# A transformer block with top-2 experts: results formed in place, loads and set-up reordered, upper rows scaled on ScalarE through four buffers

**Profiler page.** The page is one execution under the profiler, slowest core; times in us unless marked ns, Lnnn a source line. Parts: engine busy times, 40 slices in busy tenths (PEclk is TensorE's granted clock), DMA queues, the critical chain, the costliest instruction groups (busy, mean ns, idle before and its releaser), DMA issues.

```text
span 1321.1 us, 39601 instructions
## 1 busy us (share of the span) xinstructions
PE 1186.8 (90%) x14527; PEld 1096.3 (83%) x14528; DVE 844.6 (64%) x2298; ACT 441.5 (33%) x802; POOL 600.7 (45%) x714
## 2 busy tenths in 40 slices
PE   5989999999999999999996529999999999999960
PEld 3878888888888888888895529999999999999960
DVE  5677796988877978879787634443443344344447
ACT  2443443344434444344332222222222222222210
POOL 3444365457555563556544050060523515334763
PEclk9989999999999999999997759999999999999985
DMA  4410013030030220310302240131231321313438
GB/s 166 144 32 25 2 42 98 3 105 34 2 121 18 64 75 2 105 34 7 117 2 81 89 146 29 41 107 62 85 105 38 104 88 59 107 40 98 145 107 282
DMA packets 70272, 99.40 MB, mean 75 GB/s; under 512 B 6640, under 2 KB 62464, under 8 KB 68880
## 3 DMA queue, kind: packets, MB, share of 16 engines
q1 hardware_dynamic: 51488, 58.25, 13.8%
q0 software_dynamic: 8448, 30.16, 6.8%
q10 hardware_dynamic: 10224, 9.31, 2.1%
HBM read 60.94 MB, written 36.75 MB: 74 GB/s over the span
## 4 chain that ended last, share of the span: by engine, by line
PE 81%; DVE 6%; POOL 4%; issue 3%; DMA 3%; ACT 2%; SPq 1%; ACTq 0%; POOLq 0%; DVEq 0%
PE pA L968 11%; PE pM L1262 11%; PE pA L1244 10%; PE pA L985 10%; PE pS L1244 10%; PE pM L1099 7%; PE pY L1058 5%; PE pS L990 4%; PE pY L1273 4%; PE pM L1089 1%; DMA hT<-mod_rows 1%; POOL h L574 1%; POOL h L571 1%; PE pM L1224 1%; PE pM L1118 1%
## 5 line engine op out<-in xcount | busy, mean ns | idle before, releaser
L701 ACT ACTIVATE work<-pA 128x512 f32<-128x512 f32 x224 | 132.5, 596 | 243.3 <-PE pA L968 132.9
L968 PE MATMUL pA<-hT_h,big 128*128 128x512 f32 x512 | 170.5, 399 | 2.0 <-ACT work L701 1.1
L704 ACT ACTIVATE hT_h<-pY 128x768 fp32r<-128x768 f32 x71 | 57.6, 811 | 277.9 <-PE pY L1273 277.9
L1262 PE MATMUL pM<-big,hT_h 128*128 x781 | 147.0, 283 | 2.1 <-DVE hT_l L1755 2.0
L1244 PE MATMUL pA<-big,hC_h 128*128 x568 | 145.5, 338 | 1.1 <-DVE hC_l L1750 1.1
L1377 DVE STREAM_TRANSPOSE AT<-sm 32x256 f32<-32x256 f32 x256 | 111.2, 434 | 42.5 <-PE pY L1058 36.4
L1244 PE MATMUL pS<-big,hC_h 128*128 x568 | 137.3, 323 | 0.0
L1262 PEld LDWEIGHTS pM<-big,hT_h 128*128 128x128 f32 x781 | 124.3, 188 | 5.0 <-issue 4.9
L968 PEld LDWEIGHTS pA<-hT_h,big 128*128 128x128 f32 x512 | 96.0, 187 | 27.0 <-ACT work L701 1.9
L1262 PE MATMUL pM<-big,hT_l 128*128 x426 | 116.2, 280 | 0.0
L1755 DVE TENSOR_TENSOR hT_l<-pY,hT_h 128x768 fp32r<-128x768 f32 x71 | 68.0, 957 | 74.7 <-ACT hT_h L704 74.7
(11 more groups left out here) (230 smaller groups left out, 3008.6 us busy)
## 6 DMA issues: line engine op xcount, KB each, us to landing
expert_rows<-zrow SPq DMA_DIRECT2D x8, 1152.0 KB, 6.9
YT<-dispatched_rows SPq DMA_DIRECT2D x71, 128.0 KB, 2.1
expert_rows<-YT ACTq DMA_DIRECT2D x71, 128.0 KB, 1.7
work<-w POOLq DMA_DIRECT2D x6, 1408.0 KB, 7.4
x_sb<-x SPq DMA_DIRECT2D x8, 512.0 KB, 7.3
xr<-x SPq DMA_DIRECT2D x8, 512.0 KB, 7.9
rows<-mod_rows SPq DMA_DIRECT2D x8, 512.0 KB, 9.0
x_after_attention<-x SPq DMA_DIRECT2D x8, 512.0 KB, 3.2
```

Of the source, the lines that this page charges most:

```text
L701: nc.scalar.activation(dst, src, ACT.Copy).then_inc(s_pe, 1)
L704: nc.scalar.activation(dst, src, ACT.Copy).then_inc(s, 1)
L968: last = mm(pA[:, (KD + 7 * g + i) % 2, :], still, moving, start=(k == 0 and m == 0), stop=(k == KD - 1 and m == 2))
L1262: last = mm(pXY[:, 1, 0:D], still, moving, start=(c == 0 and m == 0), stop=(c == FC - 1 and m == 1))
```

**Timings so far.**

| | us |
|---|---|
| time, median of 3 | 1327.74 |
| the profiled execution, its own time | 1322.84 |
| span of the profiled execution | 1321.1 |
| TensorE (PE) busy | 1186.8 (90%) |
| VectorE (DVE) busy | 844.6 (64%) |
| GpSimd (POOL) busy | 600.7 (45%) |
| ScalarE (ACT) busy | 441.5 (33%) |
| stretch 80 to 660 us: PE busy | 563.53 of 580 |
| stretch 700 to 760 us: PE busy | 36.22 of 60 |
| stretch 760 to 1200 us: PE busy | 412.30 of 440 |
| stretch 1285 to 1321 us: DVE busy | 27.45 of 36, PE 0, DMA share 0.88 |
| two value projections of the chain (24 matmuls, L985) | 2.8 |

**Computes.**

```python
x = L0_attn_x                                   # 8 x 512 x 256, float32
sa, ca, ga, sb, cb, gb = six parts of silu(c) @ wmod     # ga, gb kept at least 0.25 from zero
h = _layernorm(x) * (1 + ca) + sa
x = x + ga * attention(h)                       # 16 heads of 64, blocks of 16 on pooled levels
h = _layernorm(x) * (1 + cb) + sb
scores = softmax(h @ router_w)                  # 8 experts
expert_weights, expert_idx = top_k(scores, 2)
y = (gelu(h @ w1[e]) * (h @ v1[e])) @ w2[e]     # inner width 704, for the two experts of a row
out = sum(expert_weights * y) + bias
return x + gb * out
```

**Patch.** Six edits are made together.

- At the start GpSimd clears its buffers after VectorE has normalised the first batch, and VectorE computes `siT` and `modT` ahead of its copies of constants.
- In `group0` one of the three value projections stands before the transposes of `h2` on TensorE, and one between the scores and the routing; ScalarE evacuates in that order.
- VectorE's tables no longer wait for the store of `x_after_attention`; that wait stands in `result_rows`.
- The rows of `gb` for all batches are loaded once, and the kept rows into a buffer for each batch (the first and the last share one), mostly between the first tiles instead of in the last stage.
- In the last stage ScalarE multiplies the upper rows by their gates, into four buffers; VectorE does three operations of a whole batch each.
- Results are formed in the buffers of the lower rows and stored from there.

```diff
-        xf = [xr[:, :, :], h2[:, :, :]]
-        of = YT[:, 4:8, :].rearrange("p (a b) (c n) -> p a (b c) n", a=2, c=2)
-        frow = hT[:, :, :].rearrange("p n (r d) -> p n r d", r=2)
+        xf = [xr[:, :, :], h2[:, :, :], x_sb[:, :, :]] + [
+            f32(YN_l[:, i:i + 2, :]).rearrange("p a (c n) -> p (a c) n", n=D) for i in (0, 2)] + [
+            hT[:, :, :].rearrange("p a (c n) -> p (a c) n", n=D),
+            work[:, 4 * TT * D:5 * TT * D].rearrange("p (t n) -> p t n", n=D), xr[:, :, :]]
+        scaled = [YT[:, i:i + 2, :].rearrange("p a (c n) -> p (a c) n", n=D) for i in (0, 2, 4, 6)]
+        frow = f32(YN_h[:, :, :]).rearrange("p a (c n) -> p (a c) n", n=D)
...
+            def load_kept(b):
+                sp.dma_start(xf[b],
+                             x2_dram[bass.ds(b * SEQ, SEQ), :].rearrange("(t p) d -> p t d", p=P)).then_inc(s_xf[b], 16)
             load_rows(0, 0)
             load_rows(1, 1)
-            with sp.Fori(0, RUN // 2 - 1) as pair:
+            for j in range(2, 14):
+                sp.wait_ge(s_tx, j - 1)
+                load_rows(j, j % 2)
+                if j == 3:
+                    sp.wait_ge(s_plan, 1)
+                    sp.wait_ge(s_x2st, 16 * BATCH)
+                    sp.dma_start(frow, rows_dram[:, 4, :].partition_broadcast(P)).then_inc(s_frow, 16)
+                if j > 3 and j % 2:
+                    load_kept((j - 5) // 2)
+            with sp.Fori(7, RUN // 2) as pair:
                 for n in range(2):
-                    sp.wait_ge(s_tx, pair * 2 + (n + 1))
-                    load_rows(pair * 2 + (n + 2), n)
+                    sp.wait_ge(s_tx, pair * 2 + (n - 1))
+                    load_rows(pair * 2 + n, n)
             sp.wait_ge(s_tx, RUN - 2)
             load_rows(RUN - 1, 0)
-            sp.wait_ge(s_plan, 1)
-            sp.wait_ge(s_x2st, 16 * BATCH)
-            def load_last(b, n):
-                sp.dma_start(xf[n],
-                             x2_dram[bass.ds(b * SEQ, SEQ), :].rearrange("(t p) d -> p t d", p=P)).then_inc(s_xf[n], 16)
-                sp.dma_start(frow[:, n, 0:1, :],
-                             rows_dram[bass.ds(b, 1), 4:5, :].rearrange("a r n -> (a r) n")
-                             .partition_broadcast(P)).then_inc(s_xf[n], 16)
-            def store_last(b, n):
+            load_kept(5)
+            sp.wait_ge(s_wl, 2 * EXPERTS)
+            load_kept(6)
+            for b in range(BATCH):
                 sp.wait_ge(s_f, b + 1)
+                if b == 0:
+                    load_kept(7)
                 sp.dma_start(out[bass.ds(b * SEQ, SEQ), :].rearrange("(t p) d -> p t d", p=P),
-                             of[:, n, :, :]).then_inc(s_out[n], 16)
-            load_last(0, 0)
-            load_last(1, 1)
-            with sp.Fori(0, BATCH // 2 - 1) as pair:
-                for n in range(2):
-                    store_last(pair * 2 + n, n)
-                    load_last(pair * 2 + (n + 2), n)
+                             y_low[b]).then_inc(s_out, 16)
             for n in range(2):
-                store_last(BATCH - 2 + n, n)
-            for n in range(2):
-                sp.wait_ge(s_out[n], 8 * BATCH)
+                sp.wait_ge(s_yst[n], 8 * (RUN + 1 - 2 * n))
+            sp.wait_ge(s_out, 16 * BATCH)
...
                 nc.gpsimd.tensor_tensor(r[:, :], r[:, :], halfneg[:, :], ALU.pow).then_inc(s_rs_, 1)
             rstd(0, mv1, rstd1, s_mv1, s_ve1, s_rs1)
+            pool.wait_ge(s_xn, 1)
             nc.gpsimd.memset(zrow[:, :], 0.0).then_inc(s_b0, 1)
             nc.gpsimd.memset(AT[:, :, :, :], 0.0).then_inc(s_b0, 1)
             nc.gpsimd.memset(MG[:, :, :, :], 0.0).then_inc(s_b0, 1)
...
                 if head(b):
                     act.wait_ge(s_hp, 8 * b + 8)
                     copy(hC_h[:, :, :], hC[:, :, :], s_hch)
+                if head(b):
+                    evac_v(b, 0, 0)
                 if late(b):
                     h2_copies(b - 2)
                 if head(b):
-                    evac_v(b, 0, 0)
                     both_exps(step, 0)
                     evac_v(b, 0, 1)
                     evac_v(b, 0, 2)
...
@@ -924,6 +932,15 @@
                 tile(pair * 2 + 1, 1, True)
             tile(RUN - 1, 0, False)
             store_rows(RUN - 1, 0)
+            for n in range(2):
+                act.wait_ge(s_yst[n], 8 * (RUN + 1 - 2 * n))
+            for b in range(BATCH):
+                act.wait_ge(s_yg[b], 16 * TT)
+                if b >= 4:
+                    act.wait_ge(s_fb, TT * (b - 3))
+                for t in range(TT):
+                    nc.scalar.activation(scaled[b % 4][:, t, :], y_high[b][:, t, :], ACT.Copy,
+                                         scale=gates[:, 1, b, t:t + 1]).then_inc(s_fa, 1)
...
             def group0(b):
                 if head(b):
                     heads_qk(b, 0)
+                if head(b):
+                    heads_v(b, 0, (0,))
                 if late(b):
                     transposed_h2(b - 2)
                 if head(b):
-                    heads_v(b, 0, (0,))
                     scores(b, 0)
+                    heads_v(b, 0, (1,))
                 if late(b):
                     route(b - 2)
                 if head(b):
-                    heads_v(b, 0, (1, 2))
+                    heads_v(b, 0, (2,))
...
             stats1(0)
             normalise1(0)
-            dve.wait_ge(s_cst, 48)
...
             dve.wait_ge(s_silu, 1)
             v.tensor_scalar(sil[:, :, :], sil[:, :, :], 1.0, None, ALU.add).then_inc(s_silu, 1)
             dve.wait_ge(s_silu, 2)
@@ -1343,6 +1355,14 @@
             cols = pM[:, 0, 0:2 * KD * BATCH].rearrange("p (n b) -> p n b", b=BATCH)
             v.tensor_copy(modT[:, 0:KD, :], cols[:, 0:KD, :]).then_inc(s_mod, 1)
             v.tensor_scalar(modT[:, KD:2 * KD, :], cols[:, KD:2 * KD, :], 1.0, None, ALU.add).then_inc(s_mod, 1)
+            dve.wait_ge(s_mod, 2)
+            dve.wait_ge(s_cst, 48)
+            v.tensor_copy(ident_r, ident).then_inc(s_mk, 1)
+            v.tensor_copy(masks_r, cst[:, C_M0:C_M0 + 96]).then_inc(s_mk, 1)
+            v.tensor_copy(base[:, TT, :], cst[:, C_CAP:C_CAP + 8]).then_inc(s_ba, 1)
+            v.memset(pM[0:32 + HEADS, :, 0:D], 0.0)
+            v.memset(mx[:, :, :], 0.0).then_inc(s_yn, 8)
...
                 dve.wait_ge(s_tab, tab[0])
             dve.wait_ge(s_ba, 5 * BATCH + 1)
-            dve.wait_ge(s_x2st, 16 * BATCH)
             dve.wait_ge(s_sla, BATCH)
             count, ntile, shift, cum = (tb8[:, i, :] for i in range(4))
             did(v.tensor_copy(endi, base[:, TT, :]))
...
             def result_rows():
+                dve.wait_ge(s_x2st, 16 * BATCH)
                 slots = slotf_all[:, :, :].rearrange("p b n -> p (b n)")
                 N = BATCH * TOPK * TT
...
-            def finish(b, n):
+            def finish(b):
                 dve.wait_ge(s_ul, b + 1)
-                dve.wait_ge(s_yg[b], 16 * TT)
-                if b >= 2:
-                    dve.wait_ge(s_out[n], 16 * (b // 2))
-                for t in range(TT):
-                    v.scalar_tensor_tensor(of[:, n, t, :], y_high[b][:, t, :], gates[:, 1, b, t:t + 1],
-                                           y_low[b][:, t, :], ALU.mult, ALU.add).then_inc(s_fb, 1)
+                dve.wait_ge(s_fa, TT * (b + 1))
+                v.tensor_tensor(y_low[b], scaled[b % 4], y_low[b], ALU.add).then_inc(s_fb, TT)
                 dve.wait_ge(s_fb, TT * (b + 1))
-                dve.wait_ge(s_xf[n], 32 * (b // 2 + 1))
-                v.tensor_tensor(of[:, n, :, :], of[:, n, :, :],
-                                frow[:, n, 0:1, :].broadcast_to([P, TT, D]), ALU.mult).then_inc(s_fc, 1)
+                v.tensor_tensor(y_low[b], y_low[b], frow[:, b:b + 1, :].broadcast_to([P, TT, D]),
+                                ALU.mult).then_inc(s_fc, 1)
                 dve.wait_ge(s_fc, b + 1)
-                v.tensor_tensor(of[:, n, :, :], of[:, n, :, :], xf[n], ALU.add).then_inc(s_f, 1)
-            for n in range(2):
-                dve.wait_ge(s_yst[n], 8 * (RUN + 1 - 2 * n))
+                dve.wait_ge(s_xf[b], 16)
+                v.tensor_tensor(y_low[b], y_low[b], xf[b], ALU.add).then_inc(s_f, 1)
+            dve.wait_ge(s_frow, 16)
             for b in range(BATCH):
-                finish(b, b % 2)
+                finish(b)
```

More of the change, by code:

```diff
@@ L309, in build @@
             sem("s_" + n) for n in ("tx", "xT", "m1", "gl", "mu", "th", "hT", "m2", "yv"))
-        s_xs, s_yst, s_xf, s_out = ([sem(f"s_{n}{i}") for i in range(2)] for n in ("xs", "yst", "xf", "out"))
+        s_xs, s_yst = ([sem(f"s_{n}{i}") for i in range(2)] for n in ("xs", "yst"))
+        s_xf = [sem(f"s_xf{b}") for b in range(BATCH)]
+        s_fa = sem("s_fa")
+        s_frow, s_out = sem("s_frow"), sem("s_out")
         s_yg = [sem(f"s_yg{b}") for b in range(BATCH)]
```

**Outcome.** New time over old: 0.985, so faster.

The changed kernel takes 1305.85 us (median of 4 runs, 1302.52 to 1308.49) against 1324.76 us before (4 runs, 1319.88 to 1339.7). The ratio is 0.985, with a 95% interval of 0.9817 to 0.9883: 1.2 to 1.8% faster. The span of the profiled execution fell from 1321.1 to 1304.8 us, by 16.3 us. The page of the changed kernel begins with its span and the busy times.

A forecast was written before the change was run, and what follows sets the result against it. TensorE bounds most of the span, but the edits act where it idles: 3.5 + 7 + 3.5 + 6 - 2 = 18 us less. That gives 1304 us from spans near 1322, 1310 from the median; forecast 1306, range 1297 to 1316.

The forecast's parts named there:

- The start: Before TensorE's first siT matmuls, a wait of 15.2 us: normalisation apart from GpSimd's clearing, constants' copies behind, 3.5 us less.
- The batches: TensorE's 11.3 us in 7 waits for GpSimd's modulated rows: all but the longest, 3.7 us, hidden, about 7 us less.
- six waits of 1.27 us: In the batches, the waits for modulated rows other than the longest, each behind a value projection of about 1.4 us.
- Ahead of the tiles: VectorE's 4.40 us idle for the store of x_after_attention before the tables, chained to the first tile: 3.5 us less.
- the last scatter of GpSimd ends soon after: Ahead of the tiles, dispatching the last batch ends soon after the tails' clearing, so 3.5 us was counted.
- The last stage: After the tiles: the end moves from 1317.6 to about 1312 us, set by the last gather, 6 us less.
- gathers landed near 1306.5: In the last stage, the last gather, issued at 1303.28, lands then; scaling and three operations follow, to about 1312.
- the shorter work of VectorE: In the last stage, 3 x 1.22 = 3.7 us a batch instead of 4.1, starting some 1.5 us later, ending near 1311.
- The early loads: Between the first tiles, gb's rows loaded to all partitions on the tiles' queue may hold an early tile: 2 us more.
- The strongest case on the other side: Early loads and unrolled loop stall TensorE in many first tiles, its earlier arrival lost to other waits: near 1332 us.

**Why the prediction was right, and which terms were off.**

The kernel got faster because four idle times were shortened and TensorE's work stayed as it was (1186.8 and 1187.8 us busy). In the profiled pair the span fell by 16.3 us. It gained 4.4 at the start, 6.7 in the batches, 4.0 ahead of the tiles and 4.1 in the last stage, and 2.9 were lost again in two stages that hold stretches with the low clock. Made alone on the kernel before, the parts gave ratios of 0.9971, 0.9961, 0.9963 and 0.9991. These add up to 1.1%, and the whole change gave 1.5% (1.2 to 1.8%). The last ratio decides nothing by itself (0.9965 to 1.0017; two of its ten runs took 1327.99 and 1333.43 us); by the medians the parts gave 3.5, 5.7, 5.6 and 4.4 us, 19.2 in all against 18.9.

**The time.** 1306 us was forecast and 1305.85 measured. That the two are so close is partly luck: the last stage was sized 1.9 us too high and about 3 us of loss were not foreseen, while a cost of 2 us for the early loads did not appear and the start and the tables gave 1.4 us more than forecast.

**The start: 3.5 us forecast, 4.4 measured** (4.1 with this part made alone). VectorE's normalisation took 4.46 us while GpSimd cleared its buffers and takes 1.38 us now that GpSimd waits. The Trainium skill, page "SBUF — State Buffer", section "Who interferes with whom", says that GpSimd and a VectorE instruction in a mode that uses both port pairs exclude each other for a whole instruction. The trace agrees: beside GpSimd's clearing the first of the four operations took 3.50 us, until the large buffers were cleared, and the other three 0.40 us each; with GpSimd idle all four take 0.4. That is 3.1 us. The rest of the 4.4 is VectorE's copies of constants, 0.95 us that stood ahead of `siT`, and 0.35 us by which this execution reached its first operation earlier.

**The batches: about 7 us forecast, 6.7 in the profiled pair.** The forecast took six waits of 1.27 us for hidden by a value projection of 1.4 us. All six went, 7.6 us in all. With this reorder made alone, 3.0 us of idle time appeared in front of the scores' small matmuls and of the projection of pooled rows (the second of them, some 0.8 us, in every kernel with this order), and the batches were 4.1 us shorter. Part of the difference is one short fall of the clock that the kernel before had in its profiled execution and the changed one had not. Over all traces, the batches took 677.2 us in the mean of the four kernels with the new order and 682.7 us in the mean of four without it: 5.5 us.

**What was missing: low clock behind the batches.** After the last batch TensorE idles for 3.7 us, the granted clock falls to 0.5 and stays there while TensorE is busy again. With the new order the stretch from the last modulation on GpSimd to that on VectorE took 54.49 to 55.41 us in four kernels, without it 53.31 to 54.10 in four others: about 1.1 us between the means, 2.1 in the profiled pair. The forecast carried a gain of TensorE through this stretch whole. The code of the stretch is the same in all eight; what differs is where the clock falls and rises. In the changed kernel it was low for about 13.7 us where the kernel before had 10.2. But the other three kernels with the new order had 10.2 too, and one without it had 13.7 (and took 54.10 us, the longest of its four). So the 1.1 us go with the new order, but that the order brings them, and not the place at which the clock happened to fall, is not shown: each kernel has one trace. Another 0.8 us went in the tiles; behind the wait for the dispatched rows, too, the clock is low, and the first 24 matmuls of the experts took 3.88 + 2.42 instead of 3.68 + 1.94 us.

**Ahead of the tiles: 3.5 us forecast, 4.0 measured.** With the store's wait moved alone, TensorE waited 17.4 instead of 21.2 us for the first dispatched rows, and the kernel took 1319.01 instead of 1324.64 us. That the last scatter of GpSimd ends soon after was foreseen: in the changed kernel the load follows its end by 2.4 us and waits last for its landing.

**The last stage: 6 us forecast (5.6 before rounding, 1317.6 less 1312), 4.1 measured.** This is the term that was sized wrong. The forecast saw that the gathers would set the end but took them to keep their pace. In the changed kernel three of the last eleven gathers, the very last among them, last 1.97 us instead of 0.95, and the last batch's scaling starts 30.4 us after the copy of the last tile's result. The forecast's figures for this place (gathers landed near 1306.5) are 29.0 us after it. With a quarter of the gathers left out, the stage took 36.9 instead of 39.5 us, and VectorE had no gap, so the gathers are the bound. They are so because of the three long ones: had these taken 0.95 us too, the last batch's scaling would by estimate have ended 29.2 us after the copy, when VectorE is busy until 29.8, and the stage would have taken about 37 us.

**What in the last stage did it.** The forecast gave part of the gain to the shorter work of VectorE, 3.7 instead of 4.1 us a batch. With the scaling put back on VectorE, in place and with the early loads kept, the stage took 38.7 us: it was 4.9 us shorter than the 43.6 of the kernel before (42.8 to 44.5 in four kernels with the old stage). The waits of VectorE there, in the kernel before (us in total, times, longest), show where these are:

```profile
DVE YT L1812 <- DMA hT<-mod_rows: 3.5, 5, 1.7
...
DVE YT L1808 <- DMA out<-YT: 1.3, 2, 1.1
```

They come to 4.8 us. The gain of the stage is the removal of waits for the loaded rows of `gb` and for the two output buffers. Scaling on ScalarE through four buffers gave nothing and cost 0.8 us: VectorE starts 1.8 us later, behind ScalarE's first batch, and of the 3.5 us that it saves over eight batches 2.4 go in the wait for the last gather. The 39.5 us came out the same in two traces with this stage, the 38.7 is one trace.

**The early loads: 2 us forecast as a cost, none found.** With the last stage and its loads made alone the tiles took 495.30 us from the first transposes to the last copy, against 495.21. The forecast had the load of `gb`'s rows to all partitions hold up an early tile's rows on the same queue; after the first tile no wait of TensorE for dispatched rows appears. The strongest case on the other side, that these loads stall many of the first tiles, fell with it.

**What to carry to other kernels.**

Ask of each idle time which single wait ends it and what would end it next. Here the store's wait gave way to a scatter and the output buffers' waits to gathers, and the second one capped the gain. Before work is moved off an engine in a tail, compare when that engine would end with when its feeder ends: taking 0.4 us a batch from VectorE was worth nothing, for the last gather came 2.4 us too late to use it. And look at what the new shape of the work does to the feeder: beside VectorE's operations on whole batches gathers took up to 1.0 us longer, beside those on 128 rows at most 0.3. To judge parts of 0.3% of such a kernel, divide the traces by marks: two kernels with the same code up to a mark reached it 4.3 us apart.

**What the runs showed of the hardware that was not expected.**

**Short falls of the clock in the middle of dense work.** In the batches, with TensorE almost always busy, the granted clock falls to 0.5 for about 3.4 us in some batches. Windows of the kernel before (busy us and count of TensorE, its weight loads, VectorE, ScalarE and GpSimd, then granted clock, DMA share, GB/s):

```profile
192.00:194.00 2.00, 2.00 (x65) 1.96 (x51) 2.00 (x3) 0.00 (x0) 2.00 (x4) 1.00 0.00 0
194.00:197.00 3.00, 3.00 (x20) 3.00 (x21) 2.83 (x16) 1.32 (x3) 1.17 (x4) 0.72 0.93 310
```

In 192 to 194 us TensorE scored and then routed, with products of 8 columns; at about 195.3 the clock fell, and the 24 projection matmuls that had just begun took 4.39 us of the chain instead of 2.8, so one such fall costs about 1.6 us. Apart from a first one near 86 us, the kernel before had it twice in the profiled execution (195 and 369 us), the changed kernel once (190 us), and of the six experiments four had it three times and two twice. The Trainium skill, page "TensorE: Matmul & The Clock Gate", Part 1, says that the gate's monitor runs freely and isn't reset when a kernel starts, so that the same code changes level at different points from run to run. By that rule these falls move from run to run, and the traces agree: the place and number of them differ between kernels whose code is the same there. Whether they also make the scatter between executions of one kernel is open, since one execution of each was traced.

**Gathers that take twice as long.** In the changed kernel three of the last eleven gathers on GpSimd took 1.97 us instead of 0.95. The traces show when. Each of the three began 0.06 us after VectorE had begun an operation on two tensors of a whole batch (1291.43 and 1291.49 for the last one) and ended 0.8 us after VectorE began the next. The kernel before has such gathers too, with other offsets:

```profile
1291.72 1.22 DVE L1812 TENSOR_TENSOR YT<-YT,hT 128x1024 f32<-128x1024 f32 x1 [1.70 <-DMA hT<-mod_rows]
1292.00 1.77 POOL L677 DMA_INDIRECT big<-expert_rows,x  x1 [0.30 <-issue]
1292.98 1.22 DVE L1815 TENSOR_TENSOR YT<-YT,xr 128x1024 f32<-128x1024 f32 x1
```

That gather began 0.28 us into the operation and took 1.77 us. With the scaling on VectorE four gathers began 0.76 us into such an operation and took 1.28 or 1.29 us. In all eight traces, offset and duration add up to 2.03 to 2.05 us for every gather that began less than 1.09 us into such an operation, and one that began later took the usual 0.95: a gather ends as if it could do its last 0.8 us only once that operation of VectorE was over. In the changed kernel, with operations and gathers both about 1.25 us apart, the worst offset came up three times. With the scaling on VectorE the last gather began 0.8 us and ended 1.5 us sooner after the copy of the last result. That VectorE's operation holds the gather up is read from this regularity; no kernel shifted the one against the other.
